# Turning the second K part with VectorE block transposes and DMA instead of TensorE, in a two-layer perceiver kernel

## The chip, the cores and the metric

One core of a Trainium2 chip runs the whole program. The metric is device time in microseconds (us). Three runs of the kernel before gave 239.98, 240.02 and 240.48 us, median 240.02 us. The profiled execution took 240.33 us.

## The reference

Two latent sequences of 32 tokens with 512 features (`x`, [2, 32, 512]) pass through six blocks, each adding its result to `x`: a quantised product with the context, self-attention, a mixture-of-experts block, a cross-attention over a context of 512 tokens per sequence, a second small attention and a final linear block with a routed low-rank part. Only the cross-attention matters here:

```
q = (LN(x) @ Wq.T)  -> 32 heads of 128          # 2 x 32 tokens
k = (ctx @ Wk.T)    -> 8 heads of 128           # 2 x 512 tokens
v = (ctx @ Wv.T)    -> 8 heads of 128
q, k = rmsnorm(q) * wq, rmsnorm(k) * wk         # over the 128 of a head
p = softmax(q @ k.T / sqrt(128) + mask)         # 4 query heads share a key head
out = (p @ v) -> [2, 32, 4096] @ Wo.T
```

Since the softmax sums over the keys, the order in which the 512 key tokens of a sequence stand in a row of scores is free until the scores meet the mask and the values.

## The kernel before, in words

**Tiling of K and V.** The keys and values of the context don't depend on `x`, so their products fill the gaps of everything ahead of the cross-attention. There are 32 *units*. A unit is 128 context tokens by 512 columns of `[Wv | Wk]` (four heads), summed over four quarters of the 512 features. A quarter is three TensorE matmuls in a split form (high times high, high times low, low times high), L372 in `fill`, so a unit is 12 matmuls. Units 0 to 7 are the first V part, units 8 to 23 are K (keys 0 to 15 in `key_of`), units 24 to 31 the second V part. Keys 0 to 7 are heads 0 to 3, keys 8 to 15 heads 4 to 7; of each eight, the first four are sequence 0 and the last four sequence 1. `FILL` says how many quarters stand at each named place of TensorE's program; the last places are `q0` (5), `rest` (47) and `last` (4). All engines run an order written out by hand; the same names (`evac("rest")`) appear in the programs of the other engines and drain the units that ended there.

**Path of one key unit.** ScalarE copies the unit from PSUM to one of three buffers `kn` (L1130), squares and sums it per head (L1138, four instructions), GpSimd makes the reciprocal root (L1333, L1337), VectorE scales the four heads (L776, one unit later in its order). Then the unit, which has tokens on the partitions, is *turned*: TensorE transposes it in four pieces into PSUM bank 2 (L381) in the second quarter of the third unit after it (`turned`), and ScalarE copies the result into `kT` (L1121), where the 128 dimensions of a head lie on the partitions and the tokens along the row. ScalarE may refill a `kn` buffer only after the key three before it is turned.

**Splits.** The weights of each part are split into a high and a low half ahead of use, by ScalarE (L1154) and VectorE (L786). Pieces 16 and 17, the weights of units 24 to 31, are split after units 18 and 21, in the middle of the K drains; TensorE waits for the low half of piece 17 before unit 24 (`wait_low`, L368).

**The ring.** Weights of the other blocks arrive as 34 items of 1 MB in ring slots (`load_item`, L284), in order on SyncE's DMA queue. Items 26 to 33 are `Wo` of the cross-attention. Item 24 and item 29 share ring slot 0. After item 30 SyncE waits for all keys to be turned and loads the mask into `kn[:, 2, :]` in four issues of 64 KB (L327), then waits for unit 31 and loads what the later blocks need.

**The attention loop** (L650 on TensorE, L1014 on VectorE) runs over 16 rounds `k` (head g = k // 2, sequence b = k % 2): scores (L657), mask subtract with row minimum on VectorE (L1019, one fused instruction from PSUM with `nmask` as the second operand), exponential on ScalarE (L1286), scaling by the reciprocal of the row sum (L1026, L1027), four transposes of the probabilities (L667), their copy (L1295), product with V (L676). Round k issues scores k, transposes of k - 2 and products of k - 3. After rounds 8, 12 and 16 two heads of the output projection follow (L633). The quarters `last` (unit 31) stand between the scores of round 0 and round 1.

**The warm-up.** TensorE starts with 33 idle matmuls of 140 columns on a constant (L401, name `first`), until the first weights are there (L390).

Of the kernel before, what the change touches and what calls it, by code (L numbers as in the profile page):

```python
# [18 lines left out]
BF16 = mybir.dt.bfloat16  # L19
# [42 lines left out]
        ("ln2", 9), ("ln2b", 1), ("route", 0), ("ffn1", 2), ("ffn2", 0), ("ffn3", 3), ("ffn4", 2), ("ln3", 5), ("ln3b", 1), ("q0", 5), ("rest", 47), ("last", 4)]  # L62


WARM = [("first", 33), ("norm4", 5), ("turn4", 3), ("soft2", 9), ("pv2", 1), ("lo", 3), ("move", 2), ("norm5", 5), ("turn5", 3), ("rank", 2)]
UNITS, TILES = 32, 8
KUNITS = 16

K_FIRST = TILES
FILL_TO = {}  # L70
_n = 0
for _name, _k in FILL:
# [17 lines left out]
router_done lg_ready re_done gate_ready gateT_psum gateT_ready  # L90
silu_in silu_done h_ready hT_psum hT_ready
qsq_done qms_ready rq_ready qn_ready qnT_psum qTx_ready
kv_unit_done kraw_ready kms_ready kms_eps rk_ready kn_ready kT_psum kT_ready v_ready
sx_done pmax_ready pexp_done pn_ready ptx_psum ptx_ready ox_done otx_ready
lq_done lk_done lv_done lqk_turned lv_turned vt_ones vt_ready qd_ready kd_ready ls_done ls_shift le_done
at_ready lo_done lo_ready of_psum of_ready ly_done
# [4 lines left out]
def build(nc, x_d, cst_d, fb_d, rw_d, ctx_d, kv_d, items_d, mask_d, late_d, ag_d, l1w_d, out_d):  # L101
    with ExitStack() as ctx:
# [53 lines left out]
        otx = lw[:, o5:o5 + SLOT].rearrange("p (h t) -> p h t", t=T)  # L156
        late = lw[:, o5 + SLOT:o5 + SLOT + L_N]
        o7 = o5 + SLOT + L_N
        last_w = [lw[:, o:o + WIDE].rearrange("p (a n) -> p a n", n=HALF) for o in (o7, o4)]
        ag_sb = r1[:, 2048:2320]  # L160
        junk = [v.rearrange("p (h n) -> p h n", h=2) for v in (r2[:, 2560:3072], ksq[:, :], kn[:, 0, :], kn[:, 1, :])]
# [62 lines left out]
        def bank(n):  # L224
            return ps[:, n, :]
# [15 lines left out]

        def turned(n):

            return key_of(n // 4 - 3) if n % 4 == 1 else None

        def quarter(n):

# [28 lines left out]
        def _(sp):  # L276
# [9 lines left out]
            def load_raw(i):  # L286
# [5 lines left out]
                if key == ("w", 3):  # L292
                    sp.wait_ge(s["q2_ready"], B)
                sp.dma_start(raw[key][:, lo:lo + n], kv_d[key[1] + 2 * (key[0] == "w")][:, lo:lo + n])\
                  .then_inc(s[f"raw_in{i}"], 16)

            for i in range(8):
                load_raw(i)
            sp.dma_start(x[:, :], x_d).then_inc(s["x_in"], 16)
# [20 lines left out]
                    sp.dma_start(fb[:, :], fb_d).then_inc(s["fb_in"], 16)  # L320
            load_raw(16)
            load_raw(17)
            for i in range(9, ITEMS - 8 + SLOTS):
                load_item(i)
            sp.wait_ge(s["kT_psum"], KUNITS)
            for g in range(4):
                sp.dma_start(nmask[S * g:S * g + S, :], mask_d).then_inc(s["mask_in"], 16)  # L327
            sp.wait_ge(s["kv_unit_done"], UNITS)
# [18 lines left out]
        def _(pe):  # L347
# [78 lines left out]
                return mm  # L426

            pe.wait_ge(s["warm_ready"], 1)
            warm("first", 7, kn[:, 0, 0:256].bitcast(BF16), 140)
            first_products()  # L430
            fill("start2")
            fill("start3")
# [187 lines left out]


            NU = KVH * B
            pe.wait_ge(s["kT_ready"], KUNITS)
            pe.wait_ge(s["qTx_ready"], 8)

            def out_heads(g):
# [23 lines left out]
            for k in range(NU + 3):  # L650
                if k < NU:
                    g, b = k // B, k % B
                    if k >= 3:
                        pe.wait_ge(s["pmax_ready"], k - 2)
                    elif k:
                        pe.wait_ge(s["v_ready"], KUNITS - 2 + k)
                    pe.matmul(bank(SBANKS[k % 3]), qTx[:, g, b, :], kT[:, g, b, :],  # L657
                              start=True, stop=True).then_inc(s["sx_done"], 1)
                    if k == 0:
                        fill("last")  # L660
                u = k - 2
                if 0 <= u < NU:
                    pe.wait_ge(s["pn_ready"], u + 1)
                    if u >= 2:
                        pe.wait_ge(s["ptx_ready"], u - 1)
                    for j in range(4):
                        mm = pe.transpose(ps[:, (2, 5)[u % 2], P * j:P * j + P], pb[u % 3][:, P * j:P * j + P], ident)  # L667
                    mm.then_inc(s["ptx_psum"], 1)
                u = k - 3
                if 0 <= u < NU:  # L670
                    g, b = u // B, u % B
                    pe.wait_ge(s["ptx_ready"], u + 1)
                    if u >= 2:
                        pe.wait_ge(s["otx_ready"], u - 1)
                    for j in range(4):
                        mm = pe.matmul(ps[:, 3 + u % 2, 0:P], V[:, g // 4, 4 * b + j, HD * (g % 4):HD * (g % 4) + HD],  # L676
                                       ptb[u % 2][:, P * j:P * j + P], start=(j == 0), stop=(j == 3))
                    mm.then_inc(s["ox_done"], 1)
                if u in (5, 9, 13):
                    for g in (u // 2 - 2, u // 2 - 1):  # L680
                        out_heads(g)
# [77 lines left out]
        def _(dve):  # L759
# [8 lines left out]
            def evac(name):  # L768

                for u in ended(*FILL_TO[name]):  # L770
                    v = key_of(u - 1)
                    if v is not None:
                        dve.wait_ge(s["rk_ready"], v + 1)
                        for g in range(4):
                            cols = kn[:, v % 3, HD * g:HD * g + HD]
                            ins = dve.tensor_scalar(cols, cols, rk[v % 2][:, g:g + 1], None, ALU.mult)  # L776
                        ins.then_inc(s["kn_ready"], 1)
                    for i in DVE_SPLIT_AFTER.get(u, ()):
                        split(i)

# [233 lines left out]
            for u in range(NU + 2):  # L1014
                if u < NU:
                    dve.wait_ge(s["sx_done"], u + 1)
                    if u >= 3:
                        dve.wait_ge(s["ptx_psum"], u - 2)
                    dve.tensor_tensor_reduce(pb[u % 3], bank(SBANKS[u % 3]), nmask, 1.0, 3.0e38, ALU.add, ALU.min,  # L1019
                                             pmx[:, u:u + 1]).then_inc(s["pmax_ready"], 1)  # L1020
                if u == 0:
                    evac("last")
                if u >= 1 and u <= NU:
# [88 lines left out]
        def _(act):  # L1112
            def evac(name):
                n0, n1 = FILL_TO[name]
                for n in range(n0, n1):
# [10 lines left out]
                    k = key_of(u)  # L1126
                    if k is not None:
                        if k >= 3:
                            act.wait_ge(s["kT_psum"], k - 2)
                        act.activation(kn[:, k % 3, :], unit_bank(u), ACT.Copy).then_inc(s["kraw_ready"], 1)  # L1130
                        act.wait_ge(s["kraw_ready"], k + 1)
                        if k >= 2:
# [324 lines left out]
```

## Time and profile before

| | |
|---|---|
| runs | 239.98, 240.02, 240.48 us |
| profiled execution | 240.33 us, its span 238.4 us (1.93 us lie around the span) |
| mean granted TensorE clock | 0.996 |
| busy, share of span | TensorE 97%, ScalarE 48%, VectorE 47%, GpSimd 12% |
| chain that ended last | TensorE 89%, VectorE 3%, ScalarE 3%, DMA 2% |
| DMA | 52.86 MB, mean 222 GB/s, idle from about 119 to 145 us |

The chain is followed back from the last instruction, at each step to what released it; the shares say in which engine's work the time lies. Times in the rows are microseconds from the start of the span. A matmul's end is modelled, so a row of matmuls can overlap the next one; the starts are the safer reading.

### The profile page before, as it was taken

Reading aid. Unit: us, or ns where it says so; the run is one execution under the profiler, and the core shown is the slowest. Engines: PE = TensorE matmul, PEld = TensorE weight load, DVE = VectorE, ACT = ScalarE, POOL = GpSimd, SP = SyncE. Lnnn points to the kernel's source line nnn. Section 1 sums busy time; section 2 is a strip of 40 time slices with the busy share of each in tenths; the row PEclk is TensorE's granted clock in tenths of the full one; section 3 lists DMA queues with packets and bytes.
Section 4 is the critical chain, followed back from the end, with each engine's and each line's share of the span. In section 5 each row is a group of like instructions: output and inputs, shape, how many; then the busy total and the mean of one; then the engine's idle time right before and its main releaser. Section 6 shows DMA issues by size and latency. Waiting matters only on the chain.

```text
span 238.4 us, 4424 instructions
## 1 busy us (share of the span) xinstructions
PE 230.3 (97%) x1725; PEld 156.2 (66%) x1725; DVE 112.6 (47%) x331; ACT 114.7 (48%) x320; POOL 29.6 (12%) x49
## 2 busy tenths in 40 slices
PE   6999999999999999999999999999999999999993
PEld 5878767778545565633577888875776767755551
DVE  1889816535497410624351420016652626066862
ACT  4579243755742341534488853236575666401210
POOL 1000011234202020331324320000000000000000
PEclk9999999999999999999999999999999999999998
DMA  6999988908799999979940001006999000023000
GB/s 211 371 402 419 418 357 294 410 10 293 301 352 382 425 430 419 422 246 419 411 199 0 0 4 44 0 0 208 397 420 377 14 0 0 3 51 129 5 3 22
DMA packets 12357, 52.86 MB, mean 222 GB/s; under 512 B 1264, under 2 KB 4720, under 8 KB 7344
## 3 DMA queue, kind: packets, MB, share of 16 engines
q1 hardware_dynamic: 11824, 51.72, 56.2%
q10 hardware_dynamic: 512, 0.85, 1.0%
q8 instruction: 14, 0.23, 0.4%
q14 instruction: 7, 0.06, 0.1%
HBM read 52.44 MB, written 0.13 MB: 221 GB/s over the span
## 4 chain that ended last, share of the span: by engine, by line
PE 89%; DVE 3%; ACT 3%; DMA 2%; issue 2%; DVEq 0%; ACTq 0%
PE ps L372 35%; PE ps L676 6%; PE ps L612 6%; PE ps L524 6%; PE ps L657 6%; PE ps L633 5%; PE ps L424 4%; PE ps L574 3%; PE ps L667 3%; PE ps L381 3%; PE ps L401 2%; DMA kT<-in_kv 2%; PE ps L646 2%; PE ps L733 1%; PE ps L476 1%
## 5 line engine op out<-in xcount | busy, mean ns | idle before, releaser
L372 PE MATMUL ps<-wsp,cts 128*128 128x512 f32 x372 | 93.3, 400 | 0.0
L372 PEld LDWEIGHTS ps<-wsp,cts 128*128 128x128 f32 x372 | 67.7, 188 | 16.4 <-issue 2.1
L1019 DVE CUSTOM_DVE_ANT_0 r<-ps,kn 128x512 f32<-128x512 f32 x16 | 11.1, 691 | 29.2 <-PE ps L657 29.2
L776 DVE TENSOR_SCALAR kn<-kn,sc 128x128 f32<-128x128 f32 x64 | 13.9, 279 | 13.8 <-POOL sc L1337 13.7
L1286 ACT ACTIVATE r<-r,sc 128x512 f32<-128x512 f32 x16 | 11.6, 724 | 16.1 <-DVE sc L1019 16.1
L1138 ACT ACTIVATE ksq<-kn 128x128 f32<-128x128 f32 x64 | 19.0, 298 | 0.5
L1143 ACT ACTIVATE V<-ps 128x512 f32<-128x512 f32 x16 | 9.3, 595 | 16.8 <-PE ps L372 16.8
L676 PE MATMUL ps<-r,V 128*128 128x128 f32 x128 | 17.0, 277 | 0.1
L1337 POOL TENSOR_TENSOR sc<-sc 128x4 f32<-128x4 f32 x16 | 16.6, 1039 | 1.3
L657 PE MATMUL ps<-kT,r 128*128 128x512 f32 x32 | 16.5, 602 | 0.0
L676 PEld LDWEIGHTS ps<-r,V 128*128 128x128 f32 x128 | 15.5, 192 | 0.5 <-ACT r L1295 0.5
L1130 ACT ACTIVATE kn<-ps 128x512 f32<-128x512 f32 x16 | 9.5, 595 | 10.5 <-PE ps L372 10.5
L667 PEld LDWEIGHTS ps<-cst,r 128*128 128x128 f32 x64 | 7.8, 141 | 8.8 <-issue 4.6
L1121 ACT ACTIVATE kT<-ps 128x512 f32<-128x512 f32 x16 | 9.4, 589 | 7.0 <-PE ps L381 7.0
L612 PE MATMUL ps<-ring,xT 128*64 128x512 f32 x56 | 12.7, 598 | 0.0
L1363 POOL TENSOR_TENSOR sc<-sc 128x1 f32<-128x1 f32 x2 | 1.1, 554 | 89.5 <-DVE sc L818 89.5
L1138 ACT ACTIVATION_READ_ACCUMULATOR ksq<-kn 128x1 f32 x64 | 12.0, 187 | 0.0
L1333 POOL TENSOR_SCALAR sc<-sc 128x4 f32<-128x4 f32 x16 | 4.2, 265 | 60.1 <-ACT ksq L1138 59.2
L524 PE MATMUL ps<-ring,xT 128*64 128x512 f32 x48 | 11.1, 595 | 0.0
L633 PE MATMUL ps<-ring,lastw 128*64 128x256 f32 x96 | 11.0, 382 | 0.0
L381 PE MATMUL ps<-cst,kn 128*128 128x128 f32 x64 | 9.6, 272 | 0.7 <-ACT kT L1121 0.7
L1295 ACT ACTIVATE r<-ps 128x512 f32<-128x512 f32 x16 | 9.3, 579 | 2.2 <-PE ps L667 2.1
(231 smaller groups left out, 303.2 us busy)
## 6 DMA issues: line engine op xcount, KB each, us to landing
ring<-in_items SPq DMA_DIRECT2D x28, 1024.0 KB, 8.0
lastw<-in_l1w SPq DMA_DIRECT2D x5, 1024.0 KB, 12.0
V<-in_items SPq DMA_DIRECT2D x4, 1024.0 KB, 8.8
kT<-in_kv SPq DMA_DIRECT2D x9, 256.0 KB, 7.1
V<-in_ctx SPq DMA_DIRECT2D x2, 1024.0 KB, 9.9
kT<-in_kv SPq DMA_DIRECT2D x4, 512.0 KB, 9.9
lastw<-in_items SPq DMA_DIRECT2D x2, 1024.0 KB, 7.6
r<-in_fb SPq DMA_DIRECT2D x1, 1408.0 KB, 5.8
```

The lines of the kernel that those rows point to most:

```text
L372: mm = pe.matmul(unit_bank(u), a, w, start=(kc == 0 and q == 0), stop=(kc == KC - 1 and q == 2))
L381: mm = pe.transpose(ps[:, 2, P * j:P * j + P], kn[:, ki % 3, P * j:P * j + P], ident)
L524: mm = pe.matmul(ps[T * h:T * h + T, n, :], xT[:, 2 * a + k, :], w[:, k, h, :], start=(a == 0 and k == 0), stop=(a == 1 and k == 1))
L612: mm = pe.matmul(ps[T * h:T * h + T, (3, 4, 6, 7)[m], :], xT[:, 2 * a + k, :], w[:, k, h, :], start=(a == 0 and k == 0), stop=(a == 1 and ...
L633: mm = pe.matmul(halves(7)[h], otx[:, GH * g + j, :], w[:, j, 256 * h:256 * h + 256], start=(g == 0 and j == 0), stop=(g == KVH - 3 and j ...
L657: pe.matmul(bank(SBANKS[k % 3]), qTx[:, g, b, :], kT[:, g, b, :], start=True, stop=True).then_inc(s["sx_done"], 1)
L667: mm = pe.transpose(ps[:, (2, 5)[u % 2], P * j:P * j + P], pb[u % 3][:, P * j:P * j + P], ident)
L676: mm = pe.matmul(ps[:, 3 + u % 2, 0:P], V[:, g // 4, 4 * b + j, HD * (g % 4):HD * (g % 4) + HD], ptb[u % 2][:, P * j:P * j + P], start=(j ...
L776: ins = dve.tensor_scalar(cols, cols, rk[v % 2][:, g:g + 1], None, ALU.mult)
L1138: ins = act.activation(ksq[:, head], kn[:, k % 3, head], ACT.Square, scale=float(HD ** -0.5), accum_out=kms[k % 2][:, g:g + 1])
L1286: act.activation(pb[u % 3], pb[u % 3], ACT.Exp, bias=pmx[:, u:u + 1], scale=-1.0, accum_out=psm[:, u:u + 1]).then_inc(s["pexp_done"], 1)
L1337: pool.tensor_tensor(rk[k % 2], kms[k % 2], nhalf, ALU.pow).then_inc(s["rk_ready"], 1)
```

## The change

Keys 0 to 7 are turned as before. Keys 8 to 15 (`moved`) no longer go through TensorE: `turned` returns None for them, so their transposes (L381) and ScalarE's copies (L1121) fall away, 8 each of four transposes and of one copy. In their place VectorE, right behind the scaling of such a key, transposes it in 32 x 32 blocks (one instruction on 128 x 512) into `k_blocks`, writing every fourth word, so that four keys interleave. `k_blocks[2]` (keys 8 to 11) is the part of `kT` that belongs to heads 4 to 7 of sequence 1, `k_blocks[3]` (keys 12 to 15) is ring slot 0. When four keys are there, SyncE moves the blocks into place with 16 DMAs of 64 KB (32 partitions, 4 heads, 512 bytes each), waits for them, and does the same for the second four. Items 29 and 30 and the mask load, which SyncE issued before, now stand behind both moves. TensorE waits for the moved keys only at head 4 (round 8). For heads 4 to 7 the score columns have token 128 c + p at place 4 p + c, so from round 8 on the mask instruction reads its scores from PSUM with a step of four words and writes its result in natural order. The warm-up has 61 matmuls of 76 columns instead of 33 of 140.

```
-WARM = [("first", 33), ...
+WARM = [("first", 61), ...
+MOVED = TILES
+MOVES = 16
+        k_blocks = {2: kT[:, 4:8, 1, :], 3: ring[:, 0, :].rearrange("p (g n) -> p g n", g=4)}
         def turned(n):
-            return key_of(n // 4 - 3) if n % 4 == 1 else None
+            k = key_of(n // 4 - 3) if n % 4 == 1 else None
+            return k if k is not None and k < MOVED else None
+        def moved(u):
+            return key_of(u) is not None and key_of(u) >= MOVED
 (SyncE)
+            def move_keys(m):
+                sp.wait_ge(s["k_turned"], 4 * m - 4)
+                b = m - 2
+                for i in range(4):
+                    src = k_blocks[m][S * i:S * i + S].rearrange("p g (j n) -> p j g n", j=4)
+                    for j in range(4):
+                        sp.dma_start(kT[S * j:S * j + S, 4:8, b, P * i:P * i + P], src[:, j])\
+                          .then_inc(s[f"k_in{m}"], 16)
-            for i in range(9, ITEMS - 8 + SLOTS):
+            for i in range(9, I_XO + 3):
                 load_item(i)
-            sp.wait_ge(s["kT_psum"], KUNITS)
+            move_keys(2)
+            sp.wait_ge(s["k_in2"], 16 * MOVES)
+            move_keys(3)
+            sp.wait_ge(s["k_in3"], 16 * MOVES)
+            for i in range(I_XO + 3, ITEMS - 8 + SLOTS):
+                load_item(i)
             for g in range(4):
                 sp.dma_start(nmask[S * g:S * g + S, :], mask_d).then_inc(s["mask_in"], 16)
 (TensorE)
-            warm("first", 7, kn[:, 0, 0:256].bitcast(BF16), 140)
+            warm("first", 7, kn[:, 0, 0:256].bitcast(BF16), 76)
-            pe.wait_ge(s["kT_ready"], KUNITS)
+            pe.wait_ge(s["kT_ready"], MOVED)
+                    if g == 4:
+                        pe.wait_ge(s[f"k_in{2 + b}"], 16 * MOVES)
 (VectorE, in evac behind the scaling)
+                        if moved(u - 1):
+                            dve.wait_ge(s["kn_ready"], v + 1)
+                            if v == 12:
+                                dve.wait_ge(s["item_used"], I_XO - 1)
+                            dve.transpose(k_blocks[v // 4].rearrange("p g (j r c) -> p c g j r", c=4, r=S)[:, v % 4],
+                                          kn[:, v % 3, :].rearrange("p (g j r) -> p g j r", j=4, r=S))\
+                               .then_inc(s["k_turned"], 1)
 (VectorE, attention loop, from round 8 on)
+                        rows = [v.rearrange("p (c n) -> p c n", c=4) for v in (pb[u % 3], nmask)]
+                        dve.tensor_tensor_reduce(rows[0], scores.rearrange("p (n c) -> p c n", c=4), rows[1], 1.0, 3.0e38,
+                                                 ALU.add, ALU.min, pmx[:, u:u + 1]).then_inc(s["pmax_ready"], 1)
 (ScalarE)
-                            act.wait_ge(s["kT_psum"], k - 2)
+                            act.wait_ge(s["kT_psum"], min(k - 2, MOVED))
+                        if k - 3 >= MOVED:
+                            act.wait_ge(s["k_turned"], k - 2 - MOVED)
```

## Rows read from the trace of the kernel before

**Rows 1.** The page, part 4: the chain that ended last, shares by engine.
```profile
PE 89%; DVE 3%; ACT 3%; DMA 2%; issue 2%; DVEq 0%; ACTq 0%
```

**Rows 2.** The chain in order of time, 115 to 165 us: start, length, what.
```profile
126.26 2.76 PE ps L372 x12
...
144.97 0.44 PE ps L381 x4
```

**Rows 3.** Timeline, 115 to 130 us: start, length, engine, what [idle before it <- releaser].
```profile
121.52 0.60 PE L381 MATMUL ps<-cst,kn 128*128 128x128 f32 x4
...
124.80 0.20 ACT L1262 ACTIVATE sc<-sc 128x1 f32<-128x1 f32 x1
...
125.39 0.59 ACT L1130 ACTIVATE kn<-ps 128x512 f32<-128x512 f32 x1
...
125.63 0.63 PE L381 MATMUL ps<-cst,kn 128*128 128x128 f32 x4 [0.74 <-ACT kT L1121]
...
126.02 3.00 PE L372 MATMUL ps<-wsp,cts 128*128 128x512 f32 x12
```

**Rows 4.** Timeline, 126 to 145 us: a key's drain, and the split of piece 17.
```profile
127.19 0.57 ACT L1121 ACTIVATE kT<-ps 128x512 f32<-128x512 f32 x1
...
128.76 0.88 DVE L776 TENSOR_SCALAR kn<-kn,sc 128x128 f32<-128x128 f32 x4 [3.95 <-POOL sc L1337]
...
132.69 1.04 ACT L1154 ACTIVATE wsp<-V 128x1024 fp32r<-128x1024 f32 x1
...
133.77 1.23 DVE L786 TENSOR_TENSOR wsp<-V,wsp 128x1024 fp32r<-128x1024 f32 x1 [1.82 <-ACT wsp L1154]
```

**Rows 5.** Groups of instructions by form: count, then busy us and mean ns.
```profile
L1286 ACT ACTIVATE r<-r,sc 128x512 f32<-128x512 f32 x16 | 11.6, 724 | 16.1 <-DVE sc L1019 16.1
...
L1019 DVE CUSTOM_DVE_ANT_0 r<-ps,kn 128x512 f32<-128x512 f32 x16 | 11.1, 691 | 29.2 <-PE ps L657 29.2
...
L1048 DVE STREAM_TRANSPOSE r<-r 128x512 f32<-128x512 f32 x2 | 2.1, 1058 | 0.1
...
L900 DVE STREAM_TRANSPOSE r<-r 128x512 f32<-128x512 f32 x1 | 0.7, 711 | 0.0
```

**Rows 6.** SyncE's issues in time; then the DMA view: KB each, us to landing.
```profile
145.43 1.73 SPq L327 DMA_DIRECT2D kn<-in_mask  x4
161.33 1.31 SPq L330 DMA_DIRECT2D lastw<-in_items  x2
...
r<-in_fb SPq DMA_DIRECT2D x1, 1408.0 KB, 5.8
...
kn<-in_mask SPq DMA_DIRECT2D x4, 64.0 KB, 1.8
...
rw_t<-in_rw SPq DMA_DIRECT2D x1, 32.0 KB, 20.5
```

**Rows 7.** Timeline, 145 to 166 us: the mask and the first rounds.
```profile
148.62 0.43 DVE L1002 TENSOR_SCALAR kn<-kn 128x512 f32<-128x512 f32 x1 [7.11 <-DMA kn<-in_mask]
...
157.51 1.02 PE L657 MATMUL ps<-kT,r 128*128 128x512 f32 x2
...
162.81 0.16 DVE L1026 RECIPROCAL sc<-sc 128x1 f32<-128x1 f32 x1
```

**Rows 8.** Timeline, 194 to 214 us: the last rounds of the loop.
```profile
198.50 0.58 ACT L1295 ACTIVATE r<-ps 128x512 f32<-128x512 f32 x1
...
199.24 0.69 DVE L1019 CUSTOM_DVE_ANT_0 r<-ps,kn 128x512 f32<-128x512 f32 x1 [0.69 <-PE ps L657]
199.47 1.06 PE L676 MATMUL ps<-r,V 128*128 128x128 f32 x8
...
200.59 0.66 PE L667 MATMUL ps<-cst,r 128*128 128x128 f32 x4
```

**Rows 9.** Timeline, 0 to 12 us: the warm-up and the first product.
```profile
1.18 3.59 PE L401 MATMUL ps<-kn 128*128 128x140 bf16 x33 [1.18 <-DVE kn L833]
...
6.01 1.20 PE L390 MATMUL ps<-wsp,cts 128*128 128x512 f32 x4 [1.24 <-ACT wsp L1154]
```

More of the change, by code:

```diff
@@ L62 @@
         ("ln2", 9), ("ln2b", 1), ("route", 0), ("ffn1", 2), ("ffn2", 0), ("ffn3", 3), ("ffn4", 2), ("ln3", 5), ("ln3b", 1), ("q0", 5), ("rest", 47), ("last", 4)]
-WARM = [("first", 33), ("norm4", 5), ("turn4", 3), ("soft2", 9), ("pv2", 1), ("lo", 3), ("move", 2), ("norm5", 5), ("turn5", 3), ("rank", 2)]
+WARM = [("first", 61), ("norm4", 5), ("turn4", 3), ("soft2", 9), ("pv2", 1), ("lo", 3), ("move", 2), ("norm5", 5), ("turn5", 3), ("rank", 2)]
 UNITS, TILES = 32, 8
@@ L92 @@
 qsq_done qms_ready rq_ready qn_ready qnT_psum qTx_ready
-kv_unit_done kraw_ready kms_ready kms_eps rk_ready kn_ready kT_psum kT_ready v_ready
+kv_unit_done kraw_ready kms_ready kms_eps rk_ready kn_ready kT_psum kT_ready k_turned k_in2 k_in3 v_ready
 sx_done pmax_ready pexp_done pn_ready ptx_psum ptx_ready ox_done otx_ready
@@ L1018, in _ @@
                         dve.wait_ge(s["ptx_psum"], u - 2)
-                    dve.tensor_tensor_reduce(pb[u % 3], bank(SBANKS[u % 3]), nmask, 1.0, 3.0e38, ALU.add, ALU.min,
-                                             pmx[:, u:u + 1]).then_inc(s["pmax_ready"], 1)
+                    scores = bank(SBANKS[u % 3])
+                    if u < TILES:
+                        dve.tensor_tensor_reduce(pb[u % 3], scores, nmask, 1.0, 3.0e38, ALU.add, ALU.min,
+                                                 pmx[:, u:u + 1]).then_inc(s["pmax_ready"], 1)
+                    else:
+                        rows = [v.rearrange("p (c n) -> p c n", c=4) for v in (pb[u % 3], nmask)]
+                        dve.tensor_tensor_reduce(rows[0], scores.rearrange("p (n c) -> p c n", c=4), rows[1], 1.0, 3.0e38,
+                                                 ALU.add, ALU.min, pmx[:, u:u + 1]).then_inc(s["pmax_ready"], 1)
                 if u == 0:
```

## The prediction, made before the result was known

> **What bounds the kernel now.** I read the page's chain first, then the chain in order of time around the stage that changes, then the timeline there, and last the DMA view. TensorE's own work is 89% of the chain [rows 1], so an instruction taken from TensorE's program shortens the kernel by its length unless something else is late in its place. From 125.6 us to 157.5 us the chain is TensorE alone: units of 12 matmuls in 2.75 us, each followed by four transposes in 0.44 us [rows 2, 3]: seven such groups of transposes, from 125.63 to 144.97 us, and an eighth at 121.52 us. Those eight are keys 8 to 15, just the ones that go. One of them also stalls: at 125.63 us TensorE had been idle for 0.74 us, because ScalarE was late with the copy of the turned key 8 [rows 3]. VectorE, ScalarE, GpSimd and the DMA queues have room in this stretch, but the loads and the loop behind it depend on them.
>
> **TensorE's gain.** At the stall: ScalarE is free at 125.00 (124.80 + 0.20) [rows 3]. Without the copy of key 8 it drains unit 19 at once, 0.60 us, and TensorE can start unit 21 at 125.65. TensorE itself gets there at about the same time: it is past the quarter before the removed transposes at 121.46, plus two quarters (1.37) and unit 20 (2.75) makes 125.6. Before, unit 21 began two quarters after 126.02 [rows 3], at 127.39. That is 1.74 us gained, in two groups of transposes and the stall. The six later groups give 6 x 0.44 = 2.64. Together 4.4 us: the first score product moves from 157.51 [rows 7] to 153.1.
>
> Can the others keep this pace? A moved key costs ScalarE 0.61 (copy) + 1.19 (squares, 126.00 to 127.19 where the row of the next copy starts [rows 4]) = 1.8 of 2.75 us; the copy that falls away gives it 0.58 back. From the end of the squares to VectorE's start are 1.57 us (127.19 to 128.76 [rows 4]), nearly all GpSimd. VectorE has 0.88 for the scaling [rows 4] plus the new transpose.
>
> **Price of the transpose.** Two rows have the same shape: 711 ns where the output is written in order, 1058 ns where consecutive elements are written 128 bytes apart [rows 5]. The new one writes 16 bytes apart, no two words adjacent; nearest is 1058, which I take. Below, 0.71; above, twice the surcharge of 347 ns, 1.4 us.
>
> With 1.06 I follow VectorE. Key 11: squares end 126.8, scaled from 128.37, turned by 130.4; move 2 may start there. Key 12: scaling from 130.4, turned 132.4, then the split of piece 17, 1.23 us [rows 4], to 133.65; ScalarE's half of it, 1.04 us [rows 4], is done at 131.5. TensorE needs that split for unit 24, at 125.65 + 3 x 2.745 = 133.9. It holds, with 0.2 us to spare, so I charge nothing. Keys 13 to 15 follow at 2.0 us each: the last is turned at 139.6. The transposes of keys 8 and 9 lie in VectorE's idle time ahead of the q rounds and of the split of piece 16. ScalarE's new wait (for the key three before) is met by more than 1 us each time; behind it would stand the drain that frees TensorE's bank.
>
> **The moves and what SyncE has queued behind them.** Here the change adds most to a queue: 32 issues and two waits, and behind them items 29 and 30 (2 MB) and the mask. The transfers themselves meet an idle DMA. Price of an issue: the four of the mask, also 64 KB on 32 partitions, took 1.73 us together, 0.43 each, and landed 1.8 us after their issue; the two loads with three-dimensional patterns took 1.31 together, 0.65 each [rows 6]. The moves are small like the first and three-dimensional like the second. I take 0.44, since the second kind has eight times as many pieces, and keep 0.35 and 0.65 as ends. A move is then 15 x 0.44 + 1.8 = 8.4 us. Move 2: 130.4 to 138.8, before key 15 is turned. Move 3: 139.65 to 148.1.
>
> Then the items go out first, and the queue delivers in order: a 32 KB load issued behind four items took 20.5 us to land [rows 6]. One load of 1408 KB that found the DMA idle landed after 5.8 us [rows 6]. Items and mask are 2304 KB, 0.92 MB more than that, 2.2 to 2.6 us at the 350 to 420 GB/s of the page's busy slices. So the mask lands 8.0 to 8.4 us after 148.1, at 156.1 to 156.5. Before, it was there at 148.6, nine microseconds ahead of the first scores [rows 7]; that cover is now all but gone. When is it needed? The reciprocal of round 0 runs at 162.81 [rows 7], behind round 1's mask instruction. Back from there: exponential 0.72 and about 0.2 for its sum, round 0's mask instruction 0.69 [rows 5] and about 0.1 for its minimum, scaling of the mask 0.43 [rows 7], in all 2.14: the mask must be there by 160.7, on the new scale by 156.3. So the delay is 0 to 0.2 us, and every microsecond more is a microsecond of the kernel. I charge 0.2.
>
> TensorE's waits for the moved keys stand at round 8, about 170 us, 20 us behind. Items 28 to 31 are used after rounds 12 and 16, over 25 us behind. Both cost nothing.
>
> **The mask instruction with a step of four words.** 691 ns now [rows 5]. No row has a VectorE read from PSUM that jumps at every element. The nearest jump is the write of the 1058 ns transpose, plus 347 ns. Ends: nothing, and twice that; I take 0.35, so 1.04 us, in eight rounds. Inside the loop there is room: ScalarE's copy ends at 199.08 and the product that needs it starts at 199.47 [rows 8]; less 0.05 for the signal this leaves 0.34, so the surcharge just fits. It does not fit once, at the end: no score product covers VectorE in the last round, the transposes at 200.59 wait for the scaling that stands behind the last mask instruction of 199.24 [rows 8]. There 0.35 us is paid.
>
> The Trainium skill, "Vector Engine (DVE) Microarchitecture Reference", section 5.2 (measured stream behaviour), says that a VectorE port runs at full rate only over runs of two adjacent words: 1.04 ns per column in order, 1.71 with the destination hopping at every element, and 2.50 for a small step of 24 words, more than for a large one. The first two agree with rows 5: (1058 - 711) / 512 = 0.68 ns more per column. If the step of 4 words behaved like that of 24, the two prices above would be those of the first rival.
>
> **Warm-up.** 33 x 140 = 4620 columns become 61 x 76 = 4636. The old one ends at 4.77 and TensorE then idles 1.24 us to 6.01, where data release it [rows 9]. Equal columns, equal end: 0. If instead each matmul needed a fixed 109 ns (3.59 / 33), 61 would last 6.6 us and end at 7.8: 1.8 us lost. The weights to load are as large as before, which speaks for a fixed part; that the old one ran at one column per 0.78 ns (109 / 140), slower than the 0.45 ns of the matmuls in use (2.75 us / 12 / 512), speaks for columns that set the pace at a slow start. I take 0, and keep the 1.8 as the end of the range for this edit.
>
> **Sum.** -4.4 + 0.2 (mask) + 0.35 (last round) = -3.85 us on the profiled execution's 240.33: 236.5. That execution lies 0.31 above the median of the runs, so on their scale 236.2.
>
> **Rivals.** First, *small steps cost twice* (surcharge 0.75 us rather than 0.35). In the transpose (1.46 us): piece 17's split ends at 134.5, TensorE loses 0.65; key 15 is turned at 141.85, the mask lands 2.25 later against a need 0.65 later, 1.6 more; with a little of it already in the 0.2, 2.1 more lost than forecast, 238.3. In the mask instruction: 0.75 exceeds the room of 0.34 by 0.41, which the loop pays over two rounds, 8 x 0.2 = 1.6, plus 0.4 more at the end: 238.2. Both: 240.3, nearly all of the gain. For it: both access patterns jump at every element. Against: the only jumping row costs 347.
>
> Second, on the other side, *the issues are dear and the mask is late*. At 0.63 us per issue move 2 ends at 141.7, move 3 at 152.9, the mask lands at 161.2, 4.9 after it is needed: -4.4 + 0.35 + 4.9 = +0.85, 240.9. From 0.60 us per issue on, the kernel is slower than before. For it: the 0.65 rows, and that move 3 waits for move 2. Against: the mask's own issues.
>
> Third, *nothing of the new costs is seen*: stepped reads from PSUM are free and the mask is in time: 235.7.
>
> Fourth, the warm-up has a fixed price of 109 ns per matmul: 238.0.
>
> **How the numbers follow.** Forecast 0.50, with its own range 235.6 to 237.4; first rival 0.21 (one of the two 0.15, both 0.06); second 0.12; third 0.12; fourth 0.05. What a measurement can tell from no change is about 0.2%, 0.5 us. Faster: all of forecast, third and fourth, the single first, and a little of the rest, 0.82. Same: half of the double case and a piece of the second, 0.05. Slower: 0.13. The range goes from 235.4 to 240.5.
>
> **What would show it.** No L381 between 121 and 145 us and TensorE's units 2.75 us apart; the first scores at 153.1. The new transposes at about 1.06 us. SyncE: 16 issues in 7 us, twice, the second from 139.7. VectorE's scaling of the mask at about 156.3, with the wait put down to the mask's DMA, and a small idle of TensorE before the first transposes of the probabilities. The eight late mask instructions at about 1.04 us. The prediction is wrong if the mask lands more than 1 us later, if unit 24 waits for a split, or if the loop's rounds from 8 on are longer than 2.19 us.

## The result and the profile after

The changed kernel takes 246.3 us (median; 245.66 to 248.81), the kernel before 240.0 on the same chip: a ratio of 1.0257, 95% interval 1.020 to 1.031. It is slower by 6.3 us where 3.8 us less were forecast, and lies outside the range. The profiled execution took 246.70 us with a span of 244.7; before it was 240.33 with 238.4. What follows compares these two spans, +6.3 us. Executions that lie more than 1.5% above the fastest of the same kernel are in a slower state of the chip and are left out wherever times are compared.

The page of the changed kernel: two rows of its part 2 (forty slices of 6.1 us), then part 4, the chain by engine and by line, which answers to [rows 1].

```profile
PE   6999999999999999999999999808999999999894
...
PEclk9999999999999999999999999975999999999999
...
PE 64%; SPq 11%; DMA 10%; DVE 5%; issue 5%; ACT 3%; POOL 1%; DVEq 0%; POOLq 0%; ACTq 0%
PE ps L395 13%; SPq L312 7%; PE ps L701 6%; PE ps L682 6%; PE ps L635 6%; PE ps L547 6%; DMA kT<-in_kv 5%; PE ps L656 4%; PE ps L447 4%; PE ps L692 3%; PE ps L597 3%; DMA kn<-in_mask 3%; PE ps L424 2%; SPq L302 2%; PE ps L669 1%
```

Before, TensorE had 89% of the chain; now 64%. SyncE's issuing queue (SPq) has 11% and DMA 10%. New in them are the moves (L312, 7%) and the mask (3%); L302 and kT<-in_kv are loads at the start of the kernel. TensorE's row falls to 8, 0, 8 in three slices, 153 to 171 us, and its clock falls with it.

The chain in order of time (start, length, what): the path goes from VectorE's transpose to SyncE and stays there.

```profile
129.73 1.12 DVE kT L807
...
130.86 0.74 SPq L312
...
131.64 0.61 SPq L312
...
140.66 2.05 DMA kT<-kT
...
142.73 0.59 SPq L312
```

The timeline of the changed kernel (columns as in [rows 3]; L395 was L372, L682 was L657, L1034 was L1002, L1183 was L1143):

```profile
121.30 20.96 PE L395 MATMUL ps<-wsp,cts 128*128 128x512 f32 x91
...
130.86 10.40 SPq L312 DMA_DIRECT2D kT<-kT  x16
142.73 10.64 SPq L312 DMA_DIRECT2D kT<-ring  x16
...
153.43 1.02 PE L682 MATMUL ps<-kT,r 128*128 128x512 f32 x2
...
154.82 0.82 SPq L292 DMA_DIRECT2D ring<-in_items  x2
155.68 2.07 SPq L350 DMA_DIRECT2D kn<-in_mask  x4
...
163.77 0.43 DVE L1034 TENSOR_SCALAR kn<-kn 128x512 f32<-128x512 f32 x1 [23.80 <-DMA kn<-in_mask]
...
166.32 2.08 PE L682 MATMUL ps<-kT,r 128*128 128x512 f32 x2 [8.24 <-ACT V L1183]
```

The gain is there: from 121.3 us TensorE does 91 matmuls of the units without a break (up to 142 us, where this view ends) where transposes and a stall stood [rows 2, 3], and the first scores come at 153.43, not 157.51 [rows 7]. Then it is lost: each of SyncE's two groups of 16 issues takes over 10 us, the mask is scaled at 163.77, and TensorE idles 8.24 us.

TensorE's clock there (columns: stretch, its length, busy us of PE, PEld, DVE, ACT and POOL, granted clock, DMA share, GB/s):

```profile
158.00:161.00 3.00, 0.08 (x1) 0.00 (x0) 0.00 (x0) 0.00 (x0) 0.00 (x0) 1.00 1.02 418
161.00:163.00 2.00, 0.00 (x0) 0.00 (x0) 0.00 (x0) 0.00 (x0) 0.00 (x0) 0.72 1.02 304
163.00:166.00 3.00, 0.00 (x0) 0.00 (x0) 1.90 (x6) 1.03 (x3) 0.00 (x0) 0.50 1.08 325
166.00:169.00 3.00, 2.68 (x6) 1.55 (x7) 1.06 (x2) 0.96 (x3) 0.00 (x0) 0.50 1.14 368
169.00:172.00 3.00, 3.00 (x10) 1.86 (x9) 1.66 (x8) 1.57 (x4) 0.00 (x0) 0.50 1.00 415
172.00:173.00 1.00, 1.00 (x9) 0.94 (x8) 0.29 (x1) 1.00 (x3) 0.00 (x0) 0.93 0.98 410
```

TensorE stopped at 158.1. The clock fell from 2.4 GHz (1.00) to 1.2 (0.50) between 161 and 163, while it was idle, and rose again only at about 172, some 6 us after work resumed: TensorE ran that work at half speed.

**The balance.** On the two spans: TensorE's gain -4.66 (first scores 4.08 earlier, although the first product with the quantised context started 0.58 later, at 26.52 against 25.94); that later start +0.58 (it comes with the new warm-up, experiment 6); the mask +8.27; the halved clock +1.9 (experiment 2). Sum +6.1 of the 6.3 measured. The mask's term comes from the kernel before: there round 2's scores follow the first scores by 4.62 us (162.13 to 157.51), so they were due at 158.05 here. From the mask's scaling to these scores are 2.55 us (163.77 to 166.32). So the scaling had to start by 155.5, and it started 8.27 later.

### The profile page after: what moved, and what is told of

Its sections match the earlier page's. It is cut to its first block, busy times and chain, and to the rows that moved or that the text cites. A ratio compares the mean times of both kernels' runs of the same rounds, so it can differ in the third digit from the quotient of the medians.

```text
span 244.7 us, 4440 instructions
## 1 busy us (share of the span) xinstructions
PE 228.4 (93%) x1716; PEld 155.3 (63%) x1721; DVE 121.2 (50%) x339; ACT 110.5 (45%) x312; POOL 29.9 (12%) x49
## 2 busy tenths in 40 slices
DMA packets 16965, 54.95 MB, mean 225 GB/s; under 512 B 1776, under 2 KB 9328, under 8 KB 11952
## 4 chain that ended last, share of the span: by engine, by line
PE 64%; SPq 11%; DMA 10%; DVE 5%; issue 5%; ACT 3%; POOL 1%; DVEq 0%; POOLq 0%; ACTq 0%
PE ps L395 13%; SPq L312 7%; PE ps L701 6%; PE ps L682 6%; PE ps L635 6%; PE ps L547 6%; DMA kT<-in_kv 5%; PE ps L656 4%; PE ps L447 4%; PE ps L692 3%; PE ps L597 3%; DMA kn<-in_mask 3%; PE ps L424 2%; SPq L302 2%; PE ps L669 1%
## 5 line engine op out<-in xcount | busy, mean ns | idle before, releaser
L395 PE MATMUL ps<-wsp,cts 128*128 128x512 f32 x372 | 91.0, 398 | 0.0
L395 PEld LDWEIGHTS ps<-wsp,cts 128*128 128x128 f32 x372 | 68.3, 188 | 16.8 <-issue 2.5
L682 PE MATMUL ps<-kT,r 128*128 128x512 f32 x32 | 18.5, 663 | 8.2 <-ACT V L1183 8.2
L1183 ACT ACTIVATE V<-ps 128x512 f32<-128x512 f32 x16 | 9.3, 594 | 17.7 <-PE ps L395 17.7
L692 PEld LDWEIGHTS ps<-cst,r 128*128 128x128 f32 x64 | 8.6, 152 | 9.2 <-issue 6.3
L1034 DVE TENSOR_SCALAR kn<-kn 128x512 f32<-128x512 f32 x1 | 0.4, 427 | 23.8 <-DMA kn<-in_mask 23.8
L1057 DVE CUSTOM_DVE_ANT_0 r<-ps,kn 128x512 f32<-128x512 f32 x8 | 5.5, 692 | 13.2 <-PE ps L682 13.2
L682 PEld LDWEIGHTS ps<-kT,r 128*128 128x128 f32 x32 | 5.4, 208 | 10.0 <-ACT V L1183 9.1
L692 PE MATMUL ps<-cst,r 128*128 128x128 f32 x64 | 10.6, 293 | 0.1
```

The source lines that it names most:

```text
L395: mm = pe.matmul(unit_bank(u), a, w, start=(kc == 0 and q == 0), stop=(kc == KC - 1 and q == 2))
```

## Experiments

**1 and 2. Is it the mask, and is the clock a loss of its own?** My theory after the result: the mask behind the moves and behind 2 MB of items makes the whole loss. In `mask_first` the four issues of the mask go out directly behind those of move 3:

```
             move_keys(3)
+            for g in range(4):
+                sp.dma_start(nmask[S * g:S * g + S, :], mask_d).then_inc(s["mask_in"], 16)
             sp.wait_ge(s["k_in3"], 16 * MOVES)
             (items 29 and 30, the mask's loop taken away behind them)
```

> The changed kernel with one edit: SyncE issues the mask load right behind the 16 issues of move 3, ahead of the wait for that move and ahead of items 29 and 30. Theory A (the mask's lateness and what it causes is the whole loss): the mask's issue starts at 153.4 instead of 155.7 us and meets no 2 MB in front, so it lands by 157 us, about when it is needed; TensorE idles under 1.5 us between scores 1 and 2, its granted clock stays at 1.0, and the time is 235.5 to 237 us. Rival B (VectorE's transposes, the moves and the stepped score reads cost by themselves): 240 us or more, although the mask is in time.

```profile
153.28 1.98 SPq L347 DMA_DIRECT2D kn<-in_mask  x4
...
156.80 0.43 DVE L1034 TENSOR_SCALAR kn<-kn 128x512 f32<-128x512 f32 x1 [16.98 <-DMA kn<-in_mask]
...
159.34 1.12 PE L682 MATMUL ps<-kT,r 128*128 128x512 f32 x2 [1.42 <-ACT V L1183]
```

Measured: 238.84 us, ratio 0.994 (0.991 to 0.997); profiled 237.99 with a span of 235.5 and clock 0.997. One loop moved in SyncE's program gives back 7.5 us. The stall shrinks from 8.24 to 1.42 us, and the need worked out above agrees: first scores 153.28, so scaling by 155.35, and it came at 156.80, 1.45 late. The stall and the clock are as theory A had them. The time is 1.8 us above its range of 235.5 to 237, and 1.2 below rival B's 240: part of the wait is still there.

`warm_fill` keeps the late mask and holds TensorE busy with 36 idle matmuls of 512 columns behind the scores of round 1 (`if k == 1: warm("hold", 7)`).

> The changed kernel with 36 idle matmuls (512 columns of a constant, about 7.7 us) in TensorE's program behind the scores of round 1, where it otherwise idles 8.2 us for the mask. The mask is as late as before. Theory A (of the 6.3 us lost, about 3 are the halved clock after the idle time): the granted clock stays 1.00 from 160 to 172 us and the time falls by 2.5 to 3.5 us, to about 243. Rival B (the clock row is a by-product, the work around 166 to 172 us waits for VectorE and ScalarE anyway): less than 1 us.

```profile
157.76 7.93 PE L424 MATMUL ps<-cst 128*128 128x512 bf16 x36
...
164.86 0.43 DVE L1036 TENSOR_SCALAR kn<-kn 128x512 f32<-128x512 f32 x1 [25.05 <-DMA kn<-in_mask]
...
167.41 1.12 PE L682 MATMUL ps<-kT,r 128*128 128x512 f32 x2 [1.71 <-ACT V L1185]
```

Its window at 169 us:

```profile
169.00:172.00 3.00, 2.83 (x15) 1.61 (x14) 2.09 (x8) 2.59 (x6) 0.00 (x0) 1.00 1.05 434
```

Measured: 245.67 us (245.42 to 246.8), span 243.9. The clock stays at 1.00, and the same two score matmuls take 1.12 us where they took 2.08. From the mask's scaling to the end are 79.0 us against 80.9: the low clock cost 1.9 us in the span. In this execution the mask was itself 1.1 us later, for a reason that is not shown, and the median time is only 0.6 us lower, which is inside the spread of the two kernels (245.42 to 246.8 and 245.66 to 248.81). So the 1.9 us are read from the trace and are not confirmed by the time, where theory A's 2.5 to 3.5 us did not come. Filling the hole saves little; the hole is the loss.

**3. The warm-up alone, in the changed kernel.** `old_warm` goes back to 33 matmuls of 140 columns.

> The changed kernel with the warm-up of the kernel before (33 matmuls of 140 columns). In the profile the first product starts at 6.01 us with either warm-up, but the product with the quantised context starts 0.5 us later in the changed kernel. Theory A (that shift is the variation of one execution's loads, not the warm-up): no difference beyond the spread of 246 us. Rival B (the warm-up matters): 0.5 us or more faster.

Measured: 247.54 and 247.22 us; two more executions, at 251.07 and 252.27, are left out by the rule given with the result and were not profiled. The changed kernel's own four lie between 245.66 and 248.81, so a difference is not shown, and rival B's 0.5 us less did not come. The warm-up does not explain the loss. The profiled execution started the context product at 25.74, 0.78 us earlier than the changed kernel, but one issue of move 2 took 1.90 us instead of 0.60, and the mask was scaled at 164.06. The clock fell earlier in the same stall (0.76 in 158 to 161 us).

**4. Is it the number of issues?** `half_moves` issues 8 of each 16 (`for j in range(0, 4, 2)`), so half of the moved keys never arrive; the waits count 8.

> The changed kernel with 8 instead of 16 issues per move (two of the four dimension blocks are not moved, so half of the moved keys is missing; only the time is of use). Theory A (the issue price of 0.65 us makes the mask late): move 2 ends at 138, before key 15 is turned at 140; move 3 at 147; items and mask in their old order behind it land at about 156 us; no stall of more than 1 us, clock 1.0, 235.5 to 237 us. Rival B (the 2 MB of items in front of the mask are what makes it late, whatever the issues take): the mask still lands after 160 us and the time stays over 240.

```profile
130.59 5.24 SPq L312 DMA_DIRECT2D kT<-kT  x8
139.79 5.10 SPq L312 DMA_DIRECT2D kT<-ring  x8
146.35 0.81 SPq L292 DMA_DIRECT2D ring<-in_items  x2
...
155.35 0.43 DVE L1034 TENSOR_SCALAR kn<-kn 128x512 f32<-128x512 f32 x1 [15.65 <-DMA kn<-in_mask]
...
156.79 2.23 PE L682 MATMUL ps<-kT,r 128*128 128x512 f32 x4
```

Measured: 236.87 us, ratio 0.984 (0.980 to 0.989). Again 0.65 us per issue. Half the issues are also half the bytes, but the price is not one of bytes: the loads of 1 MB behind the moves are issued in 0.41 us each (0.82 and 0.81 for two). Move 3 now starts when key 15 is turned, and not when move 2 is done. The mask is scaled at 155.35, just at the need (155.2, worked out as above from first scores at 153.16), and no stall is left, with the 2 MB still in front of the mask. The 236.9 us are within 0.7 of the 236.2 forecast. They are not what a move of 8.4 us would have given: move 3 ended here at 146.3, 1.8 us ahead of the forecast's 148.1.

**5. All of the change, without the delay.** `mask_early` gives the mask a place that is free earlier and loads it ahead of move 2:

```
-        nmask = kn[:, 2, :]
+        nmask = r2[:, 2560:3072]          # junk[0] takes kn[:, 2, :]
+            sp.wait_ge(s["item_used"], I_SW3 + 1)
+            (the mask's four issues)
             move_keys(2)
```

> The changed kernel with the mask in a buffer of its own (512 columns that are free from the q rounds on; the scratch that was there takes the mask's old place), so that SyncE issues its load ahead of move 2, at about 120 us. Moves, items 29 and 30 and all else as in the change. Theory A (the mask's wait, 8.4 us, and the 2 us of halved clock behind it are the whole difference to the forecast): TensorE does not idle between the scores of rounds 0 and 3, the span is 234 to 234.5 us (238.4 less 4.6, plus 0.4 of the later start), about 236.4 us with what lies around it. Rival B (moves and transposes cost by contention as well): 238 or more.

Measured: 237.69 us (236.9 to 238.21), ratio 0.988 (0.983 to 0.992). Round 2's scores are no longer late (two pairs of score matmuls stand together):

```profile
154.77 1.02 PE L683 MATMUL ps<-kT,r 128*128 128x512 f32 x2
...
158.40 1.97 PE L683 MATMUL ps<-kT,r 128*128 128x512 f32 x4
```

From the first scores to the end are 80.93 us (235.7 - 154.77), and in the kernel before 80.89 (238.4 - 157.51). So the loop costs the same with the stepped mask instruction as without. The profiled execution had its context product late, at 27.85, because its first products ran slowly. The second group of them, in the changed kernel and then here:

```profile
7.04 1.08 PE L416 MATMUL ps<-wsp,cts 128*128 128x512 f32 x4
```

```profile
7.81 1.91 PE L417 MATMUL ps<-wsp,cts 128*128 128x512 f32 x4
```

The granted clock is 1.00 in both, and what slowed them is not shown. The same is seen in the profiled executions of `mask_early_old_warm`, `copy_first` and `contig_src`, whose context products start at 27.3 to 27.9 us. In three of the six executions of `mask_early` the span is 234.2 to 234.4 us, as theory A had it (234 to 234.5); in the other three it is 235.3 to 235.7, the profiled one among them.

**6. The warm-up once more, where no mask disturbs.** `mask_early_old_warm` is `mask_early` with the warm-up of before; `before_new_warm` is the kernel before with the new one.

> The same as mask_early with the warm-up of the kernel before, 33 matmuls of 140 columns instead of 61 of 76. In the four profiles with the new warm-up the product with the quantised context starts at 26.25 to 26.5 us, in the two with the old one at 25.74 and 25.94. Theory A (the new warm-up delays the start): 0.3 to 0.6 us faster than mask_early, product at 25.9. Rival B (the loads' own variation): no difference, and the product's start varies with either.

Measured: 239.21 us over 12 executions (237.57 to 240.68), 1.5 more than `mask_early`. Eleven of the twelve had a mean clock of 0.991 to 0.993. Theory A's gain did not come, and the product started at 27.47. The timeline of the profiled one in the last layer, and behind it the windows from 224 to 230 us:

```profile
221.74 0.71 PE L740 MATMUL ps<-kn,r 32*32 32x17 f32 x60 [0.25 <-issue]
...
224.03 0.24 PE L740 MATMUL ps<-kn,r 32*32 32x17 f32 x4 [1.58 <-issue]
```

```profile
224.00:226.00 2.00, 1.81 (x40) 0.76 (x40) 1.57 (x6) 0.30 (x1) 0.00 (x0) 0.72 0.03 8
226.00:228.00 2.00, 2.00 (x10) 1.00 (x10) 0.58 (x3) 0.08 (x1) 0.00 (x0) 0.50 0.00 0
228.00:230.00 2.00, 1.84 (x13) 0.88 (x11) 0.57 (x2) 0.00 (x0) 0.00 (x0) 0.93 0.00 0
```

In this execution TensorE pauses 1.58 us inside a row of 64 small matmuls, for nothing that the profile shows; the clock then falls to 1.2 GHz for some us. In `mask_early` the same 64 run without a pause, at 1.00 (timeline, then a window):

```profile
221.70 0.74 PE L740 MATMUL ps<-kn,r 32*32 32x17 f32 x64 [0.25 <-issue]
```

```profile
223.00:225.00 2.00, 1.91 (x43) 0.89 (x44) 1.68 (x7) 0.38 (x1) 0.00 (x0) 1.00 0.00 0
```

Does the short warm-up then help any kernel?

> The kernel before with the changed kernel's warm-up alone (61 matmuls of 76 columns in place of 33 of 140). With the mask early, the old warm-up lost some 1.5 us in the median (239.2 against 237.7), by TensorE's granted clock, which fell to 0.50 for some us at the last layer. Theory 'the old warm-up shifts when the clock falls, and only in a kernel with the moved keys': the kernel before has clock 0.996 already, so the new warm-up makes it 240.0 +- 0.5. Rival 'the new warm-up is faster in any kernel': 238.5. Rival 'the short matmuls cost time outside the span, or in the loads': 240.5 to 241.5.

Measured: 241.0 us against 240.24, ratio 1.0031 (1.0004 to 1.0058). No: in that kernel it costs 0.7 us, as the last of the three theories had it, and in the loads rather than outside the span. In the profiled execution a split of weights waits for its load, and the product that stood at 25.94 comes at 26.55:

```profile
20.83 1.06 ACT L1154 ACTIVATE wsp<-kT 128x1024 fp32r<-128x1024 f32 x1 [0.91 <-DMA kT<-in_kv]
...
26.55 1.05 PE L449 MATMUL ps<-ring,r 128*32 128x512 bf16 x16 [0.95 <-DVE ring L865]
```

The warm-up itself ends no later (1.18 + 3.53 against 1.18 + 3.59 [rows 9]), and no execution of the twelve had a span under 238.6, while most of before had 238.0 to 238.7. The changed kernel has the same wait of 0.91 us, and the product at 26.52. Over the executions whose first products ran at the usual pace, the product starts at 25.74 and 25.94 with the old warm-up and at 26.25 to 26.55 with the new one. So the later start in the balance, 0.58 us, is what the new warm-up brings with it, and not the variation of one execution. How the matmuls' length reaches a load is open.

**7. Is ScalarE's order a cost?** The scores of round 2 wait for ScalarE's copy of unit 31 (L1183), which stands behind the exponential of round 0 in ScalarE's program. `copy_first` puts the copy ahead:

```
                 if u == 0:
+                    evac("last")                    # ahead of the exponential of round 0
```

> The changed kernel with two steps of ScalarE's program swapped: the V copy of unit 31 stands ahead of the exponential of round 0 instead of behind it. The mask is as late as before. Theory A (the prediction overlooked that this copy, which frees the bank of round 2's scores, is queued behind the exponential, so that the mask is needed 1.3 us earlier than worked out): round 2's scores start before the mask lands, and the time falls by 1 to 1.4 us. Rival B (it is the scaling of round 0 that decides, as worked out): no change.

```profile
158.31 1.97 PE L682 MATMUL ps<-kT,r 128*128 128x512 f32 x4
...
165.04 0.43 DVE L1034 TENSOR_SCALAR kn<-kn 128x512 f32<-128x512 f32 x1 [23.82 <-DMA kn<-in_mask]
...
167.83 1.11 PE L692 MATMUL ps<-cst,r 128*128 128x128 f32 x4 [7.54 <-DVE r L1065]
...
168.73 1.91 PE L682 MATMUL ps<-kT,r 128*128 128x512 f32 x2
```

Measured: 245.97 us (245.2 to 246.53), 0.3 less than the changed kernel and inside its spread; theory A's 1 to 1.4 us do not show in the time. Round 2's scores now stand with those of round 1 at 158.31, and TensorE waits for the probabilities instead. From the mask's scaling to the end are 79.0 us against 80.9, so by the trace the order cost 1.9 us, with the low clock still present (0.983 in the mean). The profiled execution began its context product at 27.75, 1.2 us later, by the slow first products, which hides part of it.

**8. What makes an issue dear?** In `contig_src` (on top of `mask_early`) VectorE writes the blocks so that the source of a move is contiguous; `flat_moves` makes source and destination plain rows of 512 words, which puts the blocks in the wrong places.

```
-  src = k_blocks[m][S*i:S*i+S].rearrange("p g (j n) -> p j g n", j=4)
+  src = k_blocks[m][S*i:S*i+S].rearrange("p j (g n) -> p j g n", g=4)      # contig_src
-  sp.dma_start(kT[S*j:S*j+S, 4:8, b, P*i:P*i+P], src[:, j])
+  sp.dma_start(kT[S*j:S*j+S, 4+i, b, :], k_blocks[m][S*i:S*i+S, j, :])     # flat_moves
```

> mask_early with the blocks laid out so that the source of each moving DMA is 512 contiguous words per partition; the destination stays four pieces of 512 bytes. Theory A (the price of an issue goes with the dimensions of both patterns): it falls from 0.65 us between starts to about 0.55. Rival B (the destination's pattern alone, or the number of 512-byte pieces): it stays at 0.65. VectorE's transpose now writes in another order: 1.10 us if only the step of four words counts. The time is that of mask_early either way, since the moves end long before round 8.

> The version with the mask early, with each of the 32 moves as a plain copy of 32 rows by 512 adjacent words to 32 rows by 512 adjacent words (64 KB as before, but the blocks do not come to the places where the scores look for them, so the scores are those of other keys). With blocks of the changed kernel SyncE takes 0.65 us from one issue to the next, with the source alone made contiguous it still does. Theory 'the pattern of the destination has the price' (four pieces per row in place of one): 16 issues fall from 10.4 us to about 7.0 (0.43 each, as the mask's). Rival 'a move from SBUF to SBUF has the price, whatever its pattern': 10.4 us stay. By either the time is that of the version with the mask early, 237 to 238 us, since nothing waits for the moves there.

`contig_src`, then `flat_moves`:

```profile
131.71 10.40 SPq L312 DMA_DIRECT2D kT<-kT  x16
```

```profile
130.78 10.08 SPq L312 DMA_DIRECT2D kT<-kT  x16
```

Measured: 236.79 us (236.21 to 237.22), ratio 0.984 (0.980 to 0.989), and 236.75 (two executions). The contiguous source changes the issues by nothing, the plain destination by 0.02 us each (0.63 for 0.65), though 3072 DMA packets of 16965 go away. So neither the pattern nor the number of pieces has the price. The mask's issues have the same 64 KB and the same plain shape as `flat_moves`, and cost 0.43 before [rows 6]. What still differs is the source, DRAM there and SBUF here. That the source alone has the price is argued and not shown: no run moves the same block from DRAM in this place, and loads from DRAM have no single price either. The two of [rows 6] with three-dimensional patterns took 0.65 us each, and the mask's own issues, behind the moves, 0.50 to 0.54 (2.07 us for four in the changed kernel). `contig_src` is the fastest complete version; its 0.9 us over `mask_early` are within what the start of the context product moves (27.34 against 27.85 in the profiled ones) and are not a finding.

## Why the prediction was wrong

The step that failed is the price of an issue of the moves, 0.44 us where 0.65 was measured, and with it the time at which the mask arrives. The mask's delay was charged with 0.2 us and was 8.27. The terms one by one, in the prediction's order:

**TensorE's gain: right.** 4.4 forecast; 4.66 with the later start taken out. The first scores came at 153.43 against 153.1.

**Price of the transpose: right.** 1116 and 1092 ns against 1.06 us; the first rival's 1.46 did not come. Unit 24 did not wait, key 15 was turned at 139.97 (139.6 forecast). Groups by form, count, then busy us and mean ns (L1057 and L1053 belong to the mask instruction below):

```profile
L1057 DVE CUSTOM_DVE_ANT_0 r<-ps,kn 128x512 f32<-128x512 f32 x8 | 5.5, 692 | 13.2 <-PE ps L682 13.2
...
L1053 DVE CUSTOM_DVE_ANT_0 r<-ps,kn 128x512 f32<-128x512 f32 x8 | 5.4, 690 | 6.8 <-PE ps L682 6.8
...
L807 DVE STREAM_TRANSPOSE kT<-kn 128x512 f32<-128x512 f32 x4 | 4.5, 1116 | 0.1
...
L807 DVE STREAM_TRANSPOSE ring<-kn 128x512 f32<-128x512 f32 x4 | 4.4, 1092 | 0.1
```

**The mask instruction with a step of four words: wrong, in the kernel's favour.** L1057 has the step, L1053 has not: 692 against 690 ns. Forecast +0.35, measured nothing. A step that makes a transpose's writes 1.5 times as long (1058 for 711 ns [rows 5]; 1104 ns in the mean with the step of four words) cost nothing as a read from PSUM; the row I took the price from was a write. The Trainium skill, "Vector Engine (DVE) Microarchitecture Reference", section 5.2, gives 2.50 ns per column for a small step of 24 words. By an estimate from that figure the transposes would take 1.46 us and the mask instruction 1.44. Here a step of four words costs 1.10 us as a write and nothing as a read, so the measurement decides against carrying that figure over to this step.

**The moves: the step that failed, in the price of an issue.** I took 0.44 us from the mask's issues and kept 0.65 as an end; the issues cost 0.65. Both rows stood in [rows 6], and I chose by the number of pieces, which has next to no part in it (experiment 8). There was no row of a move within SBUF. The one issue with SBUF as its source, a store of half the result, also of 64 KB, was dearer than the mask's as well, and I did not use it. SyncE's issues before:

```profile
235.72 0.54 SPq L342 DMA_DIRECT2D out_latents<-xw  x1
```

Step by step: move 2 ended at 142.7, not 138.8 (15 x 0.21 = 3.1, the start 0.46 later, the landing 2.05 rather than 1.8). That passed the time at which key 15 is turned (139.97), so move 3, which had waited for the key in my forecast, now waited for move 2 and had the whole surcharge on top. It ended at 154.8, not 148.1. From there to the scaled mask were 8.96 us, against 8.0 to 8.4. The price of an issue was the large error and not the only one: with move 3 ending at 148.1 the mask would by these rows still have been scaled at about 157.1 (an estimate, 148.1 + 8.96), some 1.6 us late and not 0.2.

The Trainium skill, "Perfetto Trace Analysis", "What 'DMA-bound' means", names the issuing engine's sequencer as one of the places where a DMA-bound kernel can be bound, its track solid with DMA slices. The trace shows that: two solid groups of 10.4 and 10.6 us while DMA is 24 to 43% busy (130 to 155 us). The page's remedy is large descriptors; here fewer and larger pieces took 0.02 of 0.65 us off an issue (experiment 8), and half as many issues took half the time (experiment 4).

**When the mask is needed: too late by about 1 us.** I worked back from the reciprocal of round 0 and got 156.3, one of two paths from the mask to TensorE. The other has less slack: exponential of round 0, then ScalarE's copy of unit 31, then the scores of round 2, 2.55 us in all, due at 158.05. It gives 155.5, 0.8 earlier, although the first scores themselves came 0.33 later than forecast; on the forecast's own scale it gives 155.2, 1.1 earlier. This is the "[8.24 <-ACT V L1183]" of the stall, a releaser that has nothing to do with the mask by its name.

**The warm-up: 0 forecast, about 0.6 us.** Equal columns did end at about the same time (1.18 + 3.94 us here, 1.18 + 3.59 before, both ahead of the first product at 6.01), but the context product came 0.58 us later, and the new warm-up alone made the kernel before 0.7 us slower (experiment 6).

**The clock: missing.** No case of mine had a long idle of TensorE followed by slow work: 1.9 us, read from the trace of `warm_fill`.

**The second rival was the case**, with chance 0.12 and the right mechanism. It said 240.9 at 0.63 us per issue. Its mask was to land at 161.2; it was scaled at 163.8 (+2.6), needed 0.8 earlier, and the clock added 1.9. The first scores came 0.3 later than it had them. 240.9 + 2.6 + 0.8 + 1.9 + 0.3 = 246.5, less the 0.35 that the mask instruction did not cost: 246.2, for 246.3 measured. The third rival's figure, 235.7, is near what the change gives once the mask is in time (236.8 to 237.7). The fourth, a fixed price of each warm-up matmul, did not come: the 61 take 3.5 to 4.1 us, 58 to 66 ns each, in all profiled executions. The chances were the second fault: I put 0.12 on a surcharge for which the profile had a row, on a queue where each step waits for the one before, and where by my own sum the mask came no earlier than it was needed. With no cover left, that called for a wider chance on that side.

## What to carry to other kernels

When small transfers join a queue, price them as issues times the dearest row, and follow the last transfer behind them to its first reader; one whose cover goes from nine microseconds to none belongs at the head of the queue. If a second move waits for the first, an error in the price of an issue counts twice. Follow a late operand on every engine's own order and not on the longest data path alone: here the wait showed up as a copy of V. Behind every stall of several microseconds, look whether the granted clock fell and how long it stayed down.

## What the runs showed of the hardware

- In these runs a 64 KB move within SBUF held SyncE's queue for 0.63 to 0.65 us per issue and landed 2.0 us after it; a third dimension of the pattern added 0.02 at most. Loads of 64 KB from DRAM held it for 0.43 us (0.50 to 0.54 behind the moves), loads of 1 MB for 0.41 with a plain pattern and 0.65 with a three-dimensional one.
- A fused VectorE instruction reading PSUM with a step of four words takes as long as one in order (692, 690 ns); a block transpose that writes with that step takes 1.10 us where one in order takes 0.71.
- After TensorE stopped at 158.1 us the granted clock was 0.72 in 161 to 163, 0.50 until 172 and 1.00 behind it, and cost 1.9 us by the trace of `warm_fill`; a pause of 1.58 us in small matmuls preceded a like fall in the last layer.
- In the kernel with the mask early, the warm-up's shape goes with the mean clock (0.991 to 0.993 in eleven of twelve executions with the old one, 0.996 to 1.0 in all six with the new); in the one profiled execution with the old one the clock fell in the last layer. What ties them is open, and so is why the new one costs the kernel before 0.7 us.
- In four profiled executions the first products ran slowly (1.91 us for four matmuls where 1.08 is usual), at a granted clock of 1.00 in the rows; why is open.
